# Another order of the pieces of work on four engines of a fused attention and expert kernel

**Trace summary.** One profiled execution on the slowest core, in us unless ns is written; L12 is line 12 of the kernel. 1 busy time (PEld: TensorE's weight loads), 2 busy tenths in 40 slices (PEclk: granted clock), 3 DMA queues, 4 the chain that ended last, 5 costly groups with the idle time before them and its releaser, 6 DMA issues.

```text
span 295.2 us, 4566 instructions
## 1 busy us (share of the span) xinstructions
PE 288.6 (98%) x1458; PEld 211.3 (72%) x1458; DVE 179.9 (61%) x477; ACT 160.9 (54%) x297; POOL 183.7 (62%) x167
## 2 busy tenths in 40 slices
PE   7999999999999999999999999999999999999995
PEld 7564667756877678866766666757668888888884
DVE  0818854646865676777464347387855756566662
ACT  2555677577479566955634352744164555546451
POOL 2125777456747577262777778766606787878781
PEclk9999999999999999999999999999999999999999
DMA  5799800000030000300662323330027236324101
GB/s 188 260 263 249 286 6 1 0 2 0 3 107 0 3 1 2 107 0 10 246 244 80 142 74 120 120 118 2 0 74 278 85 142 211 108 111 143 71 2 71
DMA packets 9575, 29.01 MB, mean 98 GB/s; under 512 B 1232, under 2 KB 2256, under 8 KB 9424
## 3 DMA queue, kind: packets, MB, share of 16 engines
q1 hardware_dynamic: 8688, 27.15, 27.6%
q10 hardware_dynamic: 864, 1.57, 1.6%
HBM read 27.54 MB, written 1.18 MB: 97 GB/s over the span
## 4 chain that ended last, share of the span: by engine, by line
PE 87%; DVE 5%; issue 3%; DMA 2%; ACT 1%; POOL 1%; ACTq 0%; DVEq 0%; POOLq 0%
PE bank L1470 16%; PE bank L1471 15%; PE bank L1472 15%; PE bank L1553 10%; PE bank L1680 9%; PE bank L1541 6%; PE bank L1513 5%; PE bank L1522 3%; PE bank L1582 3%; PE bank L1575 3%; DMA w_in<-in_w_attn 2%; PE bank L1604 1%; PE bank L1595 1%; PE bank L1568 1%; PE bank L1686 1%
## 5 line engine op out<-in xcount | busy, mean ns | idle before, releaser
L507 POOL TENSOR_TENSOR k_T<-x_T,k_T 128x512 f32<-128x512 f32 x64 | 94.7, 1489 | 41.2 <-DVE x_T L1241 31.2
L772 ACT ACTIVATE x_T<-bank 128x512 f32<-128x512 f32 x72 | 42.7, 598 | 69.4 <-PE bank L1472 68.3
L1241 DVE TENSOR_TENSOR x_T<-bank,x_T 128x512 f32<-128x512 f32 x64 | 43.8, 689 | 50.6 <-ACT x_T L772 27.6
L1470 PE MATMUL bank<-mT_hi,we_hi 128*128 128x512 f32 x144 | 62.6, 435 | 0.1
L1471 PE MATMUL bank<-mT_lo,we_hi 128*128 128x512 f32 x144 | 56.9, 395 | 0.0
L1472 PE MATMUL bank<-mT_hi,we_lo 128*128 128x512 f32 x144 | 56.8, 395 | 0.0
L1680 PE MATMUL bank<-k_T,w_in 128*128 128x512 f32 x74 | 34.7, 594 | 0.0
L1470 PEld LDWEIGHTS bank<-mT_hi,we_hi 128*128 128x128 f32 x144 | 27.1, 188 | 9.7 <-issue 3.8
L1553 PEld LDWEIGHTS bank<-vo,o_T 128*128 128x128 f32 x256 | 30.2, 192 | 4.2 <-issue 3.0
L1471 PEld LDWEIGHTS bank<-mT_lo,we_hi 128*128 128x128 f32 x144 | 27.1, 188 | 8.2 <-issue 2.9
L1553 PE MATMUL bank<-vo,o_T 128*128 128x128 f32 x256 | 31.8, 278 | 0.0
(11 more groups left out here) (131 smaller groups left out, 498.4 us busy)
## 6 DMA issues: line engine op xcount, KB each, us to landing
k_T<-comb_dram SPq DMA_DIRECT2D x32, 512.0 KB, 3.7
w_in<-in_w_gu SPq DMA_DIRECT2D x3, 768.0 KB, 4.6
w_in<-in_w_dn SPq DMA_DIRECT2D x1, 1152.0 KB, 19.0
w_in<-in_w_attn ACTq DMA_DIRECT2D x4, 256.0 KB, 5.5
w_in<-in_w_attn SPq DMA_DIRECT2D x2, 512.0 KB, 8.4
ctx_swap<-in_ctx_in SPq DMA_DIRECT2D x2, 384.0 KB, 15.7
out_x<-ctx_all SPq DMA_DIRECT2D x3, 256.0 KB, 4.7
x_all<-in_x SPq DMA_DIRECT2D x2, 256.0 KB, 6.9
```

Source lines behind the costliest of these rows:

```text
L507: pool.tensor_tensor(act[n % 4], s_u[n % 2], comb[u % RING][:, c % 2 * CW:(c % 2 + 1) * CW], ALU.mult).then_inc(weighed_ready, 1)
L772: a.activation(silu[n % 2], h_bank[n % 2][:], ACT.Silu).then_inc(silu_ready, 1)
L1241: v.tensor_tensor(into, u_bank[n % 2][:], silu[n % 2], ALU.mult).then_inc(s_u_ready, 1)
L1470: pe.matmul(dst, w_hi, m_hi, start=start, stop=False)
```

**Timings so far.**

- median of 3 runs: 295.8 us (295.69 to 295.83)
- span of the profiled execution: 295.2 us (its own time is not recorded apart from the three runs)
- TensorE matmul busy: 288.6 us, 98%, 1458 instructions
- VectorE busy: 179.9 us, 61%, 477 instructions
- ScalarE busy: 160.9 us, 54%, 297 instructions
- GpSimd busy: 183.7 us, 62%, 167 instructions
- granted TensorE clock: 1.00 in every stretch

**Task.**

```python
A = softmax(mask * (q @ k.T) + (1 - mask) * MASK_VALUE)      # q, k, v: 8 heads from layernorm(x) and ctx
x1 = layernorm(ctx + (A @ v) @ Wo) * gamma[0] + beta[0]
x  = x + layernorm(x1 + relu(x1 @ W1 + b1) @ W2 + b2) * gamma[1] + beta[1]
m  = layernorm(x)
scores = sigmoid(m @ router_w.T)             # 2 of 4 groups, then 4 of 16 experts by scores + bias
combine = 2.5 * scores / sum(scores)         # over the kept experts, 0 elsewhere
y  = einsum('etf,efd->etd', silu(m @ gate_w) * (m @ up_w), down_w)
out = x + einsum('etd,te->td', y, combine) + (silu(m @ sh_gate) * (m @ sh_up)) @ sh_down
```

**Patch.** The calls of the pieces stand in another order in the four lists, up to step 41. No piece is added, taken away or altered, and the loops behind the lists are the same. The core of the diff, with the places that the text below speaks of:

```diff
@@ GpSimd @@
             mask_rows()
+            subtract_max(0)
+
+            normalise_probs(0)
+
+            subtract_max(1)
             mask_context(2)
-
-            subtract_max(0)
-
-            subtract_max(1)
-            normalise_probs(0)
+            subtract_max(2)
+            normalise_probs(1)
             inverse_root(0, 1)
-            normalise_probs(1)
...
@@ ScalarE @@
+            take_xm(1)
+            normalise(1, 2)
+            mT_high(1)
+            router_sigmoid(0)
+            gate(0)
+            turn_x1(2)
...
-            mT_high(1)
-            heads_out(14, 1)
             gate(1)
-            router_sigmoid(0)
-            normalise(1, 2)
...
@@ VectorE @@
             mask(0)
+            maximum(0)
+
+            mask(1)
+            sum_of_exp(0)
+            maximum(1)
...
             bias_scores(0)
             group_scores(0)
+            add_ctx(13)
+            gate_up(0)
             keep_groups(0)
-            add_ctx(15)
-            gate_up(2)
-            statistics(1, 3)
+            add_ctx(14)
+            gate_up(1)
             keep_experts(0)
             combine(0)
+            gate_up(2)
+            take_combine(0)
             gate_up(3)
+            gate_up(4)
+            add_ctx(15)
+            statistics(1, 3)
             add_ffn(2)
-            take_combine(0)
-            gate_up(4)
...
@@ TensorE @@
+            turn_ctx(1)
             fold(1, 0)
-            turn_ctx(1)
             fold(1, 1)
 
+            key(1, 0)
             scores(0)
-            key(1, 0)
+            key(1, 2)
+
             key(1, 1)
-
             scores(1)
-            key(1, 2)
             key(1, 3)
 
+            key(1, 4)
             scores(2)
-            key(1, 4)
             key(1, 5)
...
             up(3)
             project(15)
+            turn_combine(0)
+            up(4)
+            up(5)
+            up(6)
+            ffn_down(2)
             down(0)
             down(1)
-            ffn_up(2, 0)
-            up(4)
-            ffn_up(2, 1)
             down(2)
-            ffn_down(2)
-            turn_combine(0)
-            up(5)
...
```

More of the change, by code:

```diff
@@ L568, in _ @@
             group_order()
-            subtract_max(11)
+            normalise_probs(10)
             inverse_root(1, 1)
+            normalise_probs(11)
             subtract_max(12)
+            subtract_max(13)
+            split_lo(3)
+            normalise_probs(12)
             add_b2(1)
-            normalise_probs(11)
-            normalise_probs(12)
-            subtract_max(13)
             subtract_max(14)
+            subtract_max(15)
             normalise_probs(13)
-            subtract_max(15)
+            inverse_root(2, 1)
             normalise_probs(14)
-            inverse_root(2, 1)
-            add_beta(2)
             normalise_probs(15)
-            add_beta(3)
[L589 to L595, removed]
+            inverse_root(3, 1)
+            split_lo(4)
+            inverse_root(1, 2)
+            add_b2(2)
+            split_lo(5)
+            add_beta(3)
             inverse_root(1, 3)
-            dn_low(0)
+            weigh(4)
             inverse_root(2, 2)
-            dn_low(1)
-            weigh(4)
             weigh(5)
             weigh(6)
+            dn_low(0)
             weigh(7)
             weigh(8)
+            add_b2(3)
             weigh(9)
@@ L607, in _ @@
             weigh(11)
-            add_b2(3)
             inverse_root(3, 2)
+            split_lo(6)
+            split_lo(7)
             weigh(12)
+            inverse_root(2, 3)
             weigh(13)
@@ L828, in _ @@
             heads_out(0, 1)
+            spread(1)
             exponent(2)
             exponent(3)
-            spread(1)
             key(2, 0)
+            heads_out(1, 0)
             key(2, 1)
+            spread(2)
+            heads_out(1, 1)
+            exponent(4)
+            heads_out(2, 0)
+            heads_out(2, 1)
+            spread(3)
             key(2, 2)
             key(2, 3)
-            heads_out(1, 0)
+            exponent(5)
+            exponent(6)
             split_hi(0)
[L840 to L847, removed]
             key(2, 4)
-            heads_out(2, 0)
             key(2, 5)
-            exponent(6)
             key(2, 6)
@@ L855, in _ @@
             heads_out(3, 1)
-            exponent(7)
[L858 to L864, removed]
+            key(2, 7)
+            split_hi(1)
+            spread(4)
+            cT_high(3)
+            heads_out(4, 0)
+            spread(5)
+            heads_out(4, 1)
+            exponent(7)
+            key(3, 0)
             normalise(1, 0)
+            turn_x1(0)
+            split_hi(2)
+            heads_out(5, 1)
             heads_out(5, 0)
-            turn_x1(0)
+            key(3, 1)
+            key(3, 2)
             spread(6)
-            key(3, 0)
-            heads_out(5, 1)
             hidden(0, 0)
@@ L877, in _ @@
             heads_out(6, 1)
+            heads_out(6, 0)
             spread(7)
-            key(3, 1)
+            key(3, 3)
             spread(8)
[L881 to L889, removed]
             key(3, 4)
             key(3, 5)
-            heads_out(8, 0)
+            heads_out(7, 0)
+            exponent(10)
+            heads_out(7, 1)
@@ L893, in _ @@
+            exponent(11)
+            spread(9)
             key(3, 6)
             key(3, 7)
+            normalise(3, 0)
+            heads_out(8, 0)
             heads_out(8, 1)
-            normalise(3, 0)
+            take_xm(0)
             spread(10)
-            heads_out(9, 1)
-            take_xm(0)
             split_hi(3)
             heads_out(9, 0)
+            heads_out(9, 1)
             normalise(1, 1)
-            exponent(11)
+            turn_x1(1)
             exponent(12)
+            mT_high(0)
@@ L907, in _ @@
+            hidden(1, 0)
+            hidden(1, 1)
             heads_out(10, 0)
+            spread(11)
+            exponent(13)
             heads_out(10, 1)
-            turn_x1(1)
-            mT_high(0)
+            exponent(14)
+            spread(12)
+            exponent(15)
+            spread(13)
+            heads_out(11, 1)
+            heads_out(11, 0)
+            heads_out(12, 0)
+            spread(14)
             split_hi(4)
+            heads_out(12, 1)
             split_hi(5)
-            hidden(1, 0)
@@ L936, in _ @@
-            take_xm(1)
-            mT_high(1)
-            heads_out(14, 1)
+            normalise(3, 1)
+            heads_out(13, 0)
+            spread(15)
+            heads_out(13, 1)
+            take_xm(1)
[4 more added lines that the diff above has]
+            turn_x1(2)
+            heads_out(14, 1)
+            heads_out(14, 0)
+            dn_high(0)
+            heads_out(15, 0)
             gate(1)
-            router_sigmoid(0)
@@ L941, in _ @@
-            normalise(1, 2)
+            hidden(2, 0)
             heads_out(15, 1)
-            heads_out(15, 0)
             gate(2)
             gate(3)
+            gate(4)
             split_hi(6)
-            turn_x1(2)
-            hidden(2, 0)
+            hidden(2, 1)
+            gate(5)
+            normalise(1, 3)
+            gate(6)
+            split_hi(7)
             dn_high(1)
[L950 to L953, removed]
+            gate(7)
@@ L1264, in _ @@
             head_sums(1)
+            cT_low(0)
+            head_sums(2)
+            centre(1)
             fold_low(0)
-            cT_low(0)
-            centre(1)
-            head_sums(2)
+            centre(2)
             fold_low(1)
-            centre(2)
             head_sums(3)
+            centre(3)
             fold_low(2)
-            centre(3)
+            statistics(0, 0)
             fold_low(3)
-            statistics(0, 0)
             cT_low(1)
             mask(0)
-            statistics(0, 1)
+            maximum(0)
             mask(1)
-            maximum(0)
+            sum_of_exp(0)
             maximum(1)
             mask(2)
-            sum_of_exp(0)
+            maximum(2)
+            mask(3)
             sum_of_exp(1)
-            mask(3)
-            maximum(2)
+            cT_low(2)
+            statistics(0, 1)
             maximum(3)
             mask(4)
-            cT_low(2)
+            sum_of_exp(2)
+            sum_of_exp(3)
+            maximum(4)
+            mask(5)
             statistics(0, 2)
[L1296 to L1300, removed]
             maximum(5)
-            mask(6)
             sum_of_exp(4)
             add_ctx(0)
-            sum_of_exp(5)
+            mask(6)
             maximum(6)
             add_ctx(1)
+            sum_of_exp(5)
+            sum_of_exp(6)
             mask(7)
@@ L1312, in _ @@
             add_ctx(2)
-            sum_of_exp(6)
-            sum_of_exp(7)
+            cT_low(3)
             add_ctx(3)
             statistics(1, 0)
-            statistics(0, 3)
+            add_ctx(4)
             mask(8)
-            cT_low(3)
             maximum(8)
```

(172 more changed lines are left out.)

194 lines of the change are left out of this document (78 added, 116 removed).

**Outcome.** Run time went up by 0.96%.

The changed kernel took 298.4 us (median of 4 runs, 297.87 to 299.71) against 295.75 us before (295.68 to 295.83): a ratio of 1.0096, with a 95% interval of 1.0068 to 1.0123. It is slower by 2.65 us, where 295.4 us had been forecast, and the range ended at 297.4 us.

The account below looks back on a forecast made before the run. The prediction took TensorE to bound the kernel, busy 288.6 of 295.2 us. It summed 295.8 - 0.76 + 0.5 = 295.5 us, a few tenths less if small stops go, and predicted 295.4 us, range 293.9 to 297.4 us.

Parts of the forecast that it names:

- slower by over 0.2%: Whole kernel: one of three outcomes, beside faster by over 0.2% (0.40) and within 0.2% (0.32); chance 0.28.
- changes of kind: TensorE's stream: switching the kind of matmul, as from scores to keys, costs about 0.1 us per new key group.
- A few tenths less: Softmax steps, placed nearer to what they wait for, may remove small stops: a few tenths of a us below 295.5 us.
- The 0.76 us ahead of the second scores goes: TensorE's wait for VectorE's first mask: keys placed ahead of the second scores remove most of 0.76 us.
- Five more groups of keys at 0.1 us, 0.5 us: Early keys on TensorE: cut into some five more groups, about 0.1 us each, adding about 0.5 us.
- Strongest way to slower: Turn of first combine weights: if other VectorE work still cuts into routing, TensorE stands some 2 us; time 297.3 us.

Follow-up runs that it names:

- the second place changed as well: Changed kernel with split_lo(1), split_lo(2) behind normalise_probs(10), heads_out(13, ...) ahead of normalise(3, 1), and three TensorE pieces moved around attend(14): 301.18 us, ratio 1.0167.

**Why the prediction was wrong.**

The forecast was 295.4 us (293.9 to 297.4), with slower by over 0.2% at 0.28; the changed kernel took 298.4 us against 295.75, a ratio of 1.0096 (1.0068 to 1.0123).

**The main cause** is that the new order takes the slack out of one chain late in attention, and VectorE's part of that chain is stretched by GpSimd. The chain is: VectorE normalises the first chunk, adds the residual and takes statistics, and GpSimd takes a root. The new lists put the softmax sum of tile 10 behind it on VectorE and the division of that softmax on GpSimd behind its root. Beside the normalise GpSimd ran two splits of expert weights and a subtraction, and its four tensor_scalars took 3.81 us. So TensorE stood 1.51 us at the turn of tile 10 (its transposition of that softmax) and 0.26 us at the next attention sums, and 0.76 us more at tile 14, where ScalarE's copies stand behind a normalise that waits for such a chain in the second chunk. That is 2.53 us of stops; from the scores of the ninth tile to the end, with the same matmuls, the changed kernel takes 2.36 us more than before (240.3 against 238.0).

The runs that show it: with the three splits of expert weights alone moved ahead of a wait that GpSimd has anyway, the normalise took 1.82 us, TensorE did not stop at tile 10, and the kernel took 296.3 us, a ratio of 1.0017 to before. With the old order up to the ninth scores and the new one behind it, the late stops were all there, 1.5 and 1.0 us, and the time was 299.5 us. With the sum and the division of tile 10 moved ahead and the splits left, the stop went to the next piece on the chain (2.00 us) and the time was 298.5 us: the length of the chain decides, not the division's place alone. The cause of the 1.51 and 0.26 us is shown by these runs. The 0.76 us at tile 14 are read from the trace; no run took them away alone. The 0.5 us that are left with the splits moved (238.5 against 238.0 us in the same stretch) could be theirs, which is not shown: the old late part in another run took 238.4 us less its one stop, so two executions differ by nearly as much.

Point by point:

- *TensorE bounds the kernel, its matmuls are unchanged, and only its waits and its changes of kind count.* Held. Its busy time went from 288.6 to 287.9 us, and the loss is in new waits.
- *"A few tenths less if the softmax steps, placed nearer to what they wait for, also remove small stops."* This step failed, and with it the sum, which had no term for new stops in the late part: they came to 2.53 us. The forecast counted the waits that the old trace had, and took closer placing as a gain. It left out how much slack each late piece had: the division of tile 10 ended 4.4 us before its use in the old order (77.42 against 81.82 us), and in the new one TensorE stood until it came. The held-up normalise was in the old trace for all to see, 2.80 us, with 1.78 us for the residual; it cost nothing there, as what stood behind it was ready before TensorE used it.
- *The 0.76 us ahead of the second scores goes.* It went: the second scores follow the keys without a stop. The gain was mis-sized, since the profiled execution of before was longer than usual there: with the old start in another run the wait was 0.42 us. And the whole early part gained about nothing: from the last folds (the matmuls on the weights just ahead of the first key) to the ninth scores it takes 49.35 us in the new order and took 49.19 us in that run with the old start (50.10 in the profiled execution). The first key now comes 2.82 us behind the folds instead of 2.25, as VectorE's low part of the first fold stands further back; putting that back, with the splits moved as well, changed the median by 0.2 us, less than the runs of either kernel differ among themselves.
- *Five more groups of keys at 0.1 us, 0.5 us.* The count is right, 14 groups before and 19 after, and the first matmul of a group behind scores still takes 0.34 us to the next start against 0.23. No run isolated what they cost together. Up to the ninth scores, with the first key put back, the new order has three more groups and no wait ahead of the second scores, and takes 49.2 us like the old start with its 0.42 us of wait, which fits a cost of some 0.1 us a group.
- *Strongest way to slower: TensorE stops some 2 us at the turn of the first combine weights (which carry the routing into the experts' sum), for 297.3 us.* Added to the forecast, 2 us make 297.4. That TensorE would stop for late work of VectorE was right in kind and near in size, by luck, as the place was wrong. The routing became faster, 12.7 us from the logits to its last step against 14.6, and TensorE turned its result at 131.28 us without a stop.

The profiled execution accounts for 2.5 of the 2.65 us (a span of 296.5 us against the 294.0 that go with before's median), and its stops for these. Open: one of the four runs of the changed kernel had a mean clock of 0.994 and took 299.71 us, so some executions may also lose clock behind a stop; the profiled one kept 1.000.

**What to carry to other kernels.**

When a reordering leaves the work alone, list for each moved piece when its result is ready and when the bounding engine wants it; the pieces whose slack shrinks to nothing set the new time, and the waits that the old trace shows set only the small possible gain. Look in the old trace for pieces that take several times their undisturbed duration beside another engine: they cost nothing while they have slack, and become the stop when it is gone. A piece that delays others can go into a wait that its engine has anyway, but look first at what it frees: here the splits moved earlier gave back 2.1 us, and moved later they held back a weight transfer and cost at least as much as they gave (299.6 us).

**What the runs showed of the hardware.**

VectorE and GpSimd held each other up, and on the long chain it was VectorE that waited. Undisturbed, one tensor_scalar of 128x128 float32 took 0.33 us; started beside GpSimd's 128x512 float32 tensor_tensors it took 0.9 to 1.3 us, up to the length of one of those, so that four took 3.81 us in the changed kernel beside three and 1.82 us beside one. GpSimd's two splits there took 1.28 and 1.31 us, and three in a row elsewhere 3.74 us. A tensor_tensor of 128x512 on VectorE took 1.78 us beside a split of GpSimd and 0.69 us with GpSimd waiting. The other way round, where VectorE's tensor_tensor had started 0.16 us ahead (with the division put first), it took 0.65 us and GpSimd's division 1.39 us instead of 1.04. The Trainium skill, page "SBUF — State Buffer", section "Who interferes with whom", says that VectorE in a 2-port mode and GpSimd share a pair of ports, that whoever issues first has it for the whole instruction and the other is fully blocked, and that a tensor_tensor with both inputs in SBUF contends with GpSimd's reads. The traces agree in who waits: the later one, 1.78 against 0.69 us for VectorE's tensor_tensor and 1.39 against 1.04 for GpSimd's. The tensor_scalar's 3.81 against 1.82 us fits the rule for a 2-port mode; which mode it ran in, no trace here shows.

A stop of TensorE can cost twice. With the splits moved later it stood 2.08 us, and then its granted clock was at half, 1.2 GHz, for about 3.4 us: 0.85, 0.50 and 0.79 in the three windows of 2 us from 94 us on, which is another 1.7 us. With the division put first it stood 2.00 us and the clock was 0.54 and 0.61 in the two windows from 88 us on, 1.7 us again; with the second place changed as well it stood 1.83 us, and the mean clock was 0.994 there too. In profiled runs with stops of 1.33, 1.45 and 1.51 us it stayed at 1.000.
